# Setup of a fused adaLN block rebuilt: grouped first norm, other load order, later sums

### Which function is being tuned?

```python
mod = (silu(c) @ wmod).reshape(8, 6, 1, 512)
sa, ca, ga, sb, cb, gb = (mod[:, i] for i in range(6))
ga, gb = [(2 * (g >= 0) - 1) * maximum(abs(g), 0.25) for g in (ga, gb)]
h = layernorm(x) * (1 + ca) + sa
q, k, v = h @ Wq + bq, h @ Wk + bk, h @ Wv + bv
# windows of 128 rows, one every 64; softmax(q k^T / sqrt(32)) @ v,
# scattered back and divided by the number of windows that hold a row
x = x + ga * (attention(q, k, v) @ Wo + bo)
h = layernorm(x) * (1 + cb) + sb
W_low = up_aux @ (lora_up @ (lora_down @ down_aux))
x = x + gb * (h @ W.T + b + h @ W_low.T)
```

### What does the change do?

The loop begins at step 0, and what steps -3 to -1 did stands ahead of it in another order. The first four tiles are normalised and transposed together, channel chunk by channel chunk into four banks (`transpose_group`), and modulated by ScalarE in place, 512 rows at a time. Tiles 4 to 7 are normalised by ScalarE. The low parts of the modulated tiles (`low_h1`, `low_h2`) are taken by VectorE from the bank instead of by GpSimd from a copy. The matmuls of the low-rank part and the gate GB come in step 0, the sums of the feed-forward weights in step 1. The rows CB and SB are multiplied by GpSimd (`late_products`) and summed by ScalarE (`late_sums`) in steps 0 to 2; SB takes CB's place in memory. Loads are issued in another order, those of Wv and Wo earlier. The number of matrix products stays the same.

```diff
...
-ST1, T1, U, KAP, R1, R2, FF1, FF2 = 8, 7, 3, 1, 0, -2, -2, -3
-FIRST = 4 - T1
+ST1, T1, U, KAP, R1, R2, FF1, FF2 = 8, 7, 3, 1, 1, -2, -2, -3
...
+        group_n = n1[:], n2[:], n3[:], n4[:]
+        group_t = bank_t1, bank_x, bank_u, bank_t2
+        ff_banks = bank_o, bank_t2, bank_x, bank_o
...
+                load_vo(0)
+                load_vo(1)
+                load_mod(SA, mod_1)
+                sp.wait_ge(qk_lo, 2)
+                load_vo(2)
+                sp.wait_ge(qk_lo, 3)
+                load_vo(3)
+                sp.wait_ge(mod_made, summed[CA])
+                load_mod(GA, mod_0)
+                sp.wait_ge(vo_lo, 2)
+                for t in range(GROUP, 2 * GROUP):
+                    load_x(t)
+                sp.wait_ge(mod_made, summed[SA])
+                load_mod(GB, mod_1)
+                sp.dma_start(down_sb, down_aux).then_inc(in_down, 16)
+                sp.dma_start(upT_sb, up_auxT).then_inc(in_up, 16)
                 sp.dma_start(ld_cols[:], down_cols).then_inc(in_lora, 16)
                 sp.dma_start(lu_cols[:], up_cols).then_inc(in_lora, 16)
-                for j in range(CH):
-                    sp.wait_ge(wq_lo, j + 1)
-                    sp.wait_ge(wk_lo, j + 1)
-                    sp.dma_start(vo_raw[:, j], vo_t[j]).then_inc(in_vo[j], 16)
-                    if j == 1:
-                        sp.wait_ge(mod_made, summed[CA])
-                        load_mod(GA, stage[:, 0])
-                load_x(GROUP)
-                load_x(GROUP + 1)
-                sp.wait_ge(wv_lo, 2)
-                sp.dma_start(down_sb, down_aux).then_inc(in_down, 16)
-                sp.wait_ge(wo_lo, 2)
-                sp.dma_start(upT_sb, up_auxT).then_inc(in_up, 16)
-                load_x(GROUP + 2)
-                load_x(GROUP + 3)
+                sp.dma_start(r1_row[:], bo.partition_broadcast(P)).then_inc(in_bo, 16)
                 sp.wait_ge(mod_made, summed[GA])
-                load_mod(GB, stage[:, 0])
-                sp.dma_start(r1_row[:], bo.partition_broadcast(P)).then_inc(in_bo, 16)
                 sp.dma_start(wt_sb, wT.rearrange("(c p) n -> p c n", p=P)).then_inc(in_wt, 16)
-                sp.wait_ge(wv_lo, CH)
-                sp.wait_ge(wo_lo, CH)
-                load_x(N - 1)
+                sp.wait_ge(vo_lo, CH)
+                for t in range(RING, GB_REP):
+                    load_x(t)
                 sp.wait_ge(mod_made, summed[GB])
-                load_mod(CB, stage[:, 0])
+                load_mod(CB, mod_1)
+                sp.wait_ge(lora_made, 1)
+                load_x(DOWN)
                 sp.wait_ge(lora_made, 2)
-                load_x(DOWN)
                 load_x(UP)
-                sp.wait_ge(row_made, ROW_GA)
-                load_x(GA_REP)
-                sp.wait_ge(z_row_made, 1)
-                load_x(Z_REP)
-                sp.wait_ge(mod_made, summed[CB])
-                load_mod(SB, stage[:, 0])
                 sp.wait_ge(row_made, ROW_GB)
                 load_x(GB_REP)
+                sp.wait_ge(late_made, CH)
+                load_mod(SB, mod_1)
                 sp.wait_ge(lora_split, 2)
                 load_x(LORA_UP)
-                sp.wait_ge(mod_made, summed[SB])
+                sp.wait_ge(late_made, 2 * CH)
                 sp.dma_start(r2_row[:], b.partition_broadcast(P)).then_inc(in_b, 16)
...
+                def transpose_group(t):
+                    pe.wait_ge(n1_made, t + 1)
+                    own = chunk(t % GROUP)
+                    for k in range(CH):
+                        last = pe.transpose(group_t[k][:, own], group_n[t % GROUP][:, chunk(k)], ident[:])
+                    last.then_inc(t1_made, 1)
...
+                value_weights(0)
+                for t in range(GROUP):
+                    transpose_group(t)
+                for j in range(1, CH):
+                    value_weights(j)
...
+                pe.wait_ge(g_lo, CH)
+                for t in range(GROUP):
+                    if t >= 2:
+                        pe.wait_ge(u_lo, t - 1)
+                    project(t, range(CH)).then_inc(u_made, 1)
+                    if t == 1:
+                        row_from(ga_rep, bank_t1, rep_made, ROW_GA, row_made)
+                    if t == 2:
+                        row_from(z_rep, bank_t2, z_rep_made, 1, z_row_made)
+                pe.wait_ge(z_row_taken, 1)
+                pe.wait_ge(ones_made, 1)
+                pe.wait_ge(z_step, 3)
+                pe.matmul(bank_t2[:, 0:2], ones[:], kap_parts[:], start=True, stop=True).then_inc(kap_summed, 1)
+                pe.wait_ge(vog_made, vo_banks.index(bank_y) + 1)
+                row_product(bv_rep, lambda w, j: ff_w[:, w, j, :], bank_y[:], bvo_made)
+                pe.wait_ge(row_taken, ROW_GA)
+                transpose_n1(GROUP)
+                pe.wait_ge(kap_taken, 2)
+                transpose_n1(GROUP + 1)
...
+                        if t == GROUP + 1:
+                            pe.wait_ge(ff_summed, 3)
...
-                        row_product(bv_rep, lambda w, j: ff_w[:, w, j, :], bank_y[:], bvo_made)
+                        pe.wait_ge(pool_init, 2)
+                        pe.wait_ge(vog_lo, CH)
+                        values(0)
+                        transpose_n1(GROUP + 2)
+                        pe.wait_ge(in_lora, 16 * 2)
+                        pe.wait_ge(in_down, 16)
+                        pe.matmul(bank_x[0:LORA, :], ld_cols[:], down_sb, start=True, stop=True).then_inc(lora_made, 1)
+                        pe.wait_ge(in_up, 16)
+                        pe.matmul(bank_o[0:LORA, :], lu_cols[:], upT_sb, start=True, stop=True).then_inc(lora_made, 1)
+                        pe.wait_ge(bvo_taken, 1)
+                        row_from(gb_rep, bank_y, rep_made, ROW_GB, row_made)
+                        transpose_n1(GROUP + 3)
+                    if s == 1:
                         ff_weights(0)
                         ff_weights(1)
+                        ff_weights(2)
...
+                def modulate_group(k):
+                    act.activation(group_t[k][:], group_t[k][:], ACT.Identity, bias=modc[:, SA, k:k + 1],
+                                   scale=modc[:, CA, k:k + 1]).then_inc(g_made, 1)
+                    act.wait_ge(g_made, k + 1)
+                    high(hT[:, HI, k, HALF:HALF + GROUP * P], group_t[k][:], g_hi)
...
+                def normalise1(t):
+                    act.wait_ge(shift_made, 1)
+                    if t > GROUP + 1:
+                        act.wait_ge(t1_made, t - 1)
+                    act.activation(n1_row(t)[:], x_sb[:, t, :], ACT.Identity, bias=shift1[:, t - GROUP:t - GROUP + 1],
+                                   scale=rstd1[:, t:t + 1]).then_inc(n1_made, 1)
...
+                def late_sums(n):
+                    for k in range(CH):
+                        act.wait_ge(late_mult, n * CH + k + 1)
+                        act.activation(mod_1[:, k, :], mod_1[:, k, :], ACT.Copy,
+                                       accum_out=modc[:, LATE_ORDER[n], k:k + 1]).then_inc(late_made, 1)
...
+                modulate1(GROUP)
+                modulate1(GROUP + 1)
+                normalise1(GROUP + 2)
+                normalise1(GROUP + 3)
...
+                            late_sums(1)
...
+                        high_values(0)
+                        act.wait_ge(gate_step, 8)
+                        repeat(gb_rep, gate_c[:]).then_inc(rep_made, 1)
+                        modulate1(GROUP + 2)
+                        act.wait_ge(lora_made, 1)
+                        high(lora_in, bank_x[0:LORA, :], lora_hi)
+                        act.wait_ge(lora_made, 2)
+                        high(up_raw, bank_o[0:LORA, :], lora_taken)
+                        act.wait_ge(row_made, ROW_GB)
+                        high(gb_row, bank_y[:], row_taken)
+                        modulate1(GROUP + 3)
...
-                        split_ff(2)
+                        late_sums(0)
...
+                def low_h1(t):
+                    dve.wait_ge(h1_hi, t - GROUP + 1)
+                    low(hT[:, LO, :, slot(t)], as_cols(t1_bank(t)[:]), hT[:, HI, :, slot(t)], h1_lo)
+                def low_h2(t):
+                    dve.wait_ge(h2_hi, t + len(h2_parts(t)))
+                    for part in h2_parts(t):
+                        low(h2T[:, t % 2, LO, part, :], as_cols(bank_t2[:])[:, part, :], h2T[:, t % 2, HI, part, :], h2_lo)
...
                     if s == 0:
+                        low_h1(GROUP)
+                        modulation(GB, mod_1, range(0, 2))
                         low_values(0)
-                        modulation(SB, stage[:, 0])
+                    t = s + T1
+                    if has(t) and s > 0:
...
+                    if s == 0:
+                        low_h1(GROUP + 1)
+                        modulation(GB, mod_1, range(2, CH))
+                        gates(GB, 4)
+                        low_h1(GROUP + 2)
```

(162 more changed lines are left out.)

570 lines of the change are left out of this document (206 added, 364 removed).

### What did one profiled run look like?

One profiled execution on the slowest core, in us unless ns is written; L12 is line 12 of the kernel. 1 busy time (PEld: TensorE's weight loads), 2 busy tenths in 40 slices (PEclk: granted clock), 3 DMA queues, 4 the chain that ended last, 5 costly groups with the idle time before them and its releaser, 6 DMA issues.

```text
span 269.4 us, 3899 instructions; the slowest of 8 cores (267.1 to 269.4 us)
## 1 busy us (share of the span) xinstructions
PE 245.7 (91%) x1244; PEld 202.6 (75%) x1244; DVE 213.3 (79%) x528; ACT 144.4 (54%) x388; POOL 128.1 (48%) x126
## 2 busy tenths in 40 slices
PE   6798779898098979999999999999999999999994
PEld 6587557576086858788888888888888888888874
DVE  1588899989989988988798978878675758786754
ACT  3633785397054577465573838374353634637332
POOL 2031053299318698381917355372532606633660
PEclk9799799999779999999999999999999999999999
DMA  5999948850251010101010100101011010110112
GB/s 116 320 305 249 344 127 198 310 195 0 43 190 39 4 19 22 39 4 39 0 43 0 39 12 29 39 1 41 1 39 39 2 39 0 41 40 0 39 43 78
DMA packets 10680, 21.07 MB, mean 78 GB/s; under 512 B 1294, under 2 KB 1550, under 8 KB 10660
## 3 DMA queue, kind: packets, MB, share of 16 engines
q1 hardware_dynamic: 10372, 20.82, 24.8%
q10 hardware_dynamic: 288, 0.01, 0.1%
HBM read 16.63 MB, written 4.19 MB: 77 GB/s over the span
## 4 chain that ended last, share of the span: by engine, by line
PE 58%; DVE 18%; DMA 11%; ACT 4%; issue 4%; POOL 3%; SPq 0%; DVEq 0%; ACTq 0%
DVE stage L812 7%; DMA x_sb<-wv_wo 5%; PE bank_v L310 5%; PE bank_v L311 5%; PE bank_v L312 5%; PE bank_o L312 4%; PE bank_o L310 4%; PE bank_o L311 4%; DMA x_sb<-wq_wk 3%; PE bank_s L310 3%; PE bank_s L312 3%; PE bank_s L311 3%; DMA stage<-wmodT 3%; PE bank_y L310 3%; PE bank_t L518 3%
## 5 line engine op out<-in xcount | busy, mean ns | idle before, releaser
L577 ACT ACTIVATE h<-bank_t,modc 128x128 f32<-128x128 f32 x116 | 43.5, 458 | 13.3 <-PE bank_t L322 11.7
L1075 POOL TENSOR_TENSOR h2T<-h,h2T 128x512 fp32r<-128x512 f32 (+1 forms) x16 | 19.6, 1228 | 48.9 <-ACT h2T L569 48.9
L1075 POOL TENSOR_TENSOR hT<-h,hT 128x512 fp32r<-128x512 f32 (+1 forms) x20 | 24.7, 1240 | 24.1 <-ACT hT L569 24.1
L748 ACT ACTIVATE soft<-bank_s,neg_max 64x128 f32<-64x128 f32 x64 | 22.6, 356 | 21.0 <-DVE neg_max L1021 20.8
L569 ACT ACTIVATE pT<-bank_s 128x256 fp32r<-128x256 f32 x16 | 6.1, 384 | 41.2 <-PE bank_s L495 41.2
L812 DVE CUSTOM_DVE_ANT_0 stage<-stage,r_row 128x512 f32<-128x512 f32 x24 | 27.2, 1187 | 0.8 <-DMA stage<-wmodT 0.7
L310 PE MATMUL bank_v<-vo_w,hT 128*128 128x512 f32 x68 | 26.7, 392 | 0.0
L311 PE MATMUL bank_v<-vo_w,hT 128*128 128x512 f32 x68 | 26.6, 392 | 0.0
L312 PE MATMUL bank_v<-vo_w,hT 128*128 128x512 f32 x68 | 26.5, 390 | 0.0
L310 PE MATMUL bank_s<-hT,uT 128*128 128x256 f32 x64 | 19.4, 303 | 7.1 <-DVE uT L927 7.1
L1079 POOL TENSOR_TENSOR rstd<-ve,minus_half 128x1 f32<-128x1 f32 x12 | 7.7, 644 | 35.8 <-DVE ve L773 35.8
(11 more groups left out here) (261 smaller groups left out, 711.6 us busy)
## 6 DMA issues: line engine op xcount, KB each, us to landing
stage<-wmodT SPq DMA_DIRECT2D x6, 1024.0 KB, 9.6
x_sb<-x SPq DMA_DIRECT2D x16, 256.0 KB, 6.5
out<-x_sb SPq DMA_DIRECT2D x15, 256.0 KB, 2.0
x_sb<-wv_wo SPq DMA_DIRECT2D x4, 512.0 KB, 13.3
x_sb<-wq_wk SPq DMA_DIRECT2D x3, 512.0 KB, 9.2
stage<-wT SPq DMA_DIRECT2D x1, 1024.0 KB, 10.7
x_sb<-wq_wk SPq DMA_DIRECT2D x2, 256.0 KB, 4.5
r_row<-bo SPq DMA_DIRECT2D x1, 256.0 KB, 8.6
```

The costliest lines, as they stand in the source:

```text
L577: last = act.activation(dst[:, k, :], src[:, chunk(k)], ACT.Identity, bias=modc[:, bias, k:k + 1], scale=modc[:, scale, k:k + 1])
L748: last = act.activation(dst[rows, keys], scores[rows, keys], ACT.Exp, bias=neg_max[rows, half + w:half + w + 1], scale=SCALE, accum_out=su ...
L1075: return pool.tensor_tensor(dst, src, high.bitcast(F32), ALU.subtract)
```

### What were the times without the change?

| | before |
|---|---|
| time, median of 3 runs | 272.56 us (271.08 to 285.68) |
| the profiled execution: time; span of its slowest core | 271.27 us; 269.4 us |
| TensorE busy | 245.7 us (91%) |
| VectorE, ScalarE, GpSimd busy | 213.3, 144.4, 128.1 us |
| TensorE busy 0 to 100 us, by tens | 5.9, 10.0, 7.6, 8.5, 9.5, 8.7, 6.4, 6.5, 9.0, 8.7 us |
| TensorE busy 100 to 220 us | 119.7 of 120 us |
| granted clock of TensorE, mean; 70 to 80 us | 0.975; 0.66 |

### Faster or slower?

Slower: a run takes 3.7% more time than it did.

The changed kernel takes 281.39 us, median of 4 runs (281.11 to 282.61), against 271.82 us (270.84 to 285.68) for the kernel before on the same chip. The ratio is 1.0373, interval 1.0314 to 1.0432: slower, by 9.6 us where 3.4 were forecast. The profiled execution took 281.11 us with a span of 279.3 us.

The account below looks back on a forecast made before the run. Setup chains over several engines bound the kernel until about 106 us, then TensorE. 272.6 - 2.6 (step 1 opens earlier) + 6.9 (longer stretch to the first feed-forward) = 276.9, taken as 276 us; range 267.5 to 282.

Parts of the forecast that it names:

- First point of the forecast: End of setup: with TensorE's longest wait there removed, the first scores start near 61 us instead of 73.
- Second point: Step 0: ScalarE's modulation of the last four tiles spends much of the gain; step 1 opens about 80.5 us, against 83.09.
- Third point: Step 1: its work is 10.7 us long, and SB's rows can be loaded only at its end.
- Fourth point: End of step 1 to first feed-forward: the chain through SB's load takes about 19 us instead of 12.1.
- Fifth point: From the first feed-forward product to the end: TensorE works almost without pause and all follows as one block.
- the rounding: Whole kernel: the sum of 276.9 us was taken as 276 because some of the waits would overlap.

### Why the forecast had the direction and not the size

**The main cause.** The kernel got slower because the first feed-forward product starts at 114.00 us in place of 105.94, and it starts later mainly because the modulation rows CB and SB are now made late, on a serial chain behind the work of step 1: ScalarE sums CB (2.46 us), SB is loaded into CB's memory (6.58 us), GpSimd multiplies it (5.22 us), and GpSimd takes the four splits of W behind that (4.12 and 1.28 us). Leaving the two rows out of the changed kernel took the loss from 3.7% to 1.9% (275.65 us), and the distance from step 1's opening to the first feed-forward from 33.9 to 29.8 us. Moving only these two rows in the kernel before made it slower by 5.0% (284.57 us), of which up to 3.9 us come from the place of another product there; the rest, some 3.6%, is about the whole change's 3.7%.

**Beside it stands a second chain of nearly the same length.** The third product of the feed-forward weights lies in the bank that the first projection of step 2 writes, and VectorE adds it up as the next to last thing of a step 1 that keeps it about 16 us (83.39 to 99.53). TensorE waits 8.8 us for it. The late rows are in this chain too: GpSimd multiplies CB (4.96 us) before it makes the norm that VectorE needs ahead of these sums, and with the rows left out the wait fell to 6.2 us. Cutting only this chain left 280.15 us (3.4% slower), with 33.6 us between step 1's opening and the first feed-forward; taking only SB's load off the first chain left 280.12 us (3.5%), with 33.8 us there. Cutting both, with the rows left out, left 273.67 us (1.2%) and 27.0 us. That is how two chains in parallel look: either cure alone wins little.

**First point of the forecast, first scores near 61 us: held.** They start at 61.09, and the wait of 7.1 us that TensorE had there is gone.

**Second point, the last four tiles spend much of that again in step 0, and step 1 opens at 80.5: held.** It opens at 80.11 on the slowest core. That it is so close is partly luck, since the eight cores open it between 75.99 and 81.02. The waits are in step 0, 4.66 us of them for the gates that follow VectorE's sum of GB. With GB summed earlier step 1 opens at 77.14 and the kernel takes 277.28 us, 2.3% slower than before instead of 3.7%.

**Third point, step 1's work is 10.7 us long: held.** From 80.11 to about 90.9, where TensorE comes to stand.

**Fourth point, "about 19" us from the end of step 1 to the first feed-forward: this term failed.** It measures 23.1 (90.9 to 114.0). The chain was named rightly up to GpSimd's products of SB, but three of its terms were too small. ScalarE's sums of CB start 3.2 us after step 1's end, not 1.5, because the exponentials ahead of them in its queue wait for VectorE's maximum at 90.96. The load takes 6.58 us, where I had taken 5; the 7.10 us of the same size of load in the busy queue before was the better estimate. And behind the products I counted a sum, a modulation and a copy, and one split of 2 us, 4.9 in all; what ends last there is another path, the four splits that GpSimd, whose turn has only just come, takes in a row, 5.43 us.

**What the forecast left out beside that term.** It put the three sums of the feed-forward weights in step 1 at nothing. Sizing the 19 us rightly would have given the time and half of the cause; and had the first chain taken only 19, the second would have held the first feed-forward all the same, as the 33.8 us with SB's load off the path show, where 29.7 (10.7 and 19) were forecast.

**Fifth point, the rest follows as one block: off by 1.8 us.** From the first feed-forward to the end it is 165.3 us against 163.5. TensorE had just stood idle for 2.7 us, and its granted clock was 0.65 from 113.9 to 118.3 us, against 1.00 for the same work before: the first feed-forward took 4.24 us in place of 2.84, its first six matmuls 0.43 us apart in place of 0.23. That is the lower of the two levels (1.2 and 2.4 GHz) against the higher, and it is 1.4 of the 1.8 us. I had not priced the clock at all.

**And the rounding went the wrong way.** I cut 276.9 to 276 because waits would overlap. They do overlap, two chains ran side by side, but the overlap shortened neither: the first feed-forward waited for the one that ended last, in full.

Added up: 3.0 us earlier at step 1 (2.6 forecast), 11.0 more from there to the first feed-forward (6.9 forecast), 1.8 behind it (0 forecast), 9.9 of span in place of 4.3.

**What fell.** That the work given to VectorE (the grouped norm, the low parts) costs the time up to step 1 or in the steady loop: from 140 to 180 us VectorE takes 34.14 us against 33.53, with TensorE full in both, and step 1 opens earlier than before. That VectorE's slow sums were the cause of the old wait, so that without them the wait goes: in the kernel before with only the two rows moved, a normalisation took 6.19 us at that place instead of the sum's 6.70, TensorE still waited 4.1 us there, and step 1 opened only 3 us earlier.

**What stays open.** With both chains cut, the kernel is still 1.2% (interval 0.6 to 1.9) slower and 27.0 us lie between step 1 and the first feed-forward instead of 22.85. The edit itself holds the last split there, for which TensorE waits 1.4 us. What the low-rank part in steps 0 to 2 and the low parts on VectorE in steps 1 and 2 add to that was not tried by itself, nor were both chains cut together with GB summed earlier.

### What carries over to other kernels?

When work is moved behind the stage that first needs its buffer, walk the new chain to its end and take each link at its measured length, every instruction of the burst included, not one for the last; a load that must wait for its buffer costs its whole latency (6.58 us here). Before forecasting the gain of shortening one chain, look for the second one that ends at the same point, and try both together. When TensorE will stand for several us just before a dense stretch, add the slower start of that stretch to the sum (1.4 us here).

### What did the runs show of the hardware?

A VectorE instruction beside a run of GpSimd instructions can be held through most of the run: 6.70 us for a sum in the kernel before, 6.19 us for a normalisation that came to stand there once the sum was gone, 1.77 us for a sum beside a split of 1.71. Taking the slow instruction away moved the hold-up to the next. It does not always happen: beside GpSimd's gating and products from 83.75 to 94.28 us in the changed kernel, no VectorE instruction took more than 1.74 us, and no run here shows what makes the difference. The Trainium skill, "SBUF — State Buffer", section "SBUF: two separate sides", says that the two engines share a pair of ports as an exclusive lock, that a VectorE instruction in a two-port mode, or with two inputs in SBUF against a GpSimd instruction that reads SBUF, takes part in it, and that the loser is fully blocked. The trace agrees so far: the time is many times the 0.68 us of the work and ends within 0.6 us of GpSimd's run. Where the section speaks of a lock for one instruction, the 6.70 us (63.53 to 70.23) lasted through five of GpSimd's in a row (63.48 to 69.68), of about 1.3 us each, and the measurement decides.

The 1 MB load of SB, with one load of 256 KB beside it, took 6.58 us from issue to landing against 7.10 for one in the busy queue before, and 6.32 in the kernel before with the rows moved. The Trainium skill, "DMA: Bandwidth & Descriptors", section "Bandwidth", has 6.15 us for a transfer of 1 MB in its table of measured loads, issued from GpSimd with the other core of the pair idle; here SyncE issues it and all eight cores run, and the trace lies 0.4 us above.

TensorE's granted clock was 0.65 in the window from 90 to 100 us, where it was busy for 1.21 us of 10. Before the change it was 1.00 in the same window, where it was busy for 8.67 us.
